# Waiting once per quad on TensorE in the edge pass of a four-layer graph network

## The diff under test

In `collect`, the waits for the one-hots, for DVE's weighed rows and for ACT's weighed rows are made only for the first item of a quad; the other three items of the quad keep only the wait for their bank. In `sums`, the wait for the places is made only in the first of the quad's two steps. The values waited for were the same for all items of a quad, and PE works in order. Nothing else differs.

```diff
@@ def sums(s):
                     q = s // 2
                     if 2 * s % G == 0:
                         tiles[2 * s // G] = item_tiles(pe, 2 * s, G)
-                    pe.wait_ge(places3_in[q % 2], 16 * (q // 2 + 1))
+                    if s % 2 == 0:
+                        pe.wait_ge(places3_in[q % 2], 16 * (q // 2 + 1))
                     if s >= 2:
                         pe.wait_ge(bent3, s - 1)
@@ def collect(t):
                     q = t // 4
-                    pe.wait_ge(onehots3_in[q % 4], 16 * (q // 4 + 1))
-                    pe.wait_ge(weighed3, q + 1)
-                    pe.wait_ge(beside3, q + 1)
+                    if t % 4 == 0:
+                        pe.wait_ge(onehots3_in[q % 4], 16 * (q // 4 + 1))
+                        pe.wait_ge(weighed3, q + 1)
+                        pe.wait_ge(beside3, q + 1)
                     if t >= 3:
                         pe.wait_ge(added3, t - 2)
```

## The computation

```python
s = x_l[src] + x_r[dst] + e_feat          # per edge, 4 heads x 64
s = jax.nn.leaky_relu(s, NEG_SLOPE)
alpha = jnp.einsum('ehc,hc->eh', s, att)
amax = jax.ops.segment_max(alpha, dst, num_segments=n)
ex = jnp.exp(alpha - amax[dst])
denom = jax.ops.segment_sum(ex, dst, num_segments=n)
alpha = ex / (denom[dst] + 1e-16)
out = jax.ops.segment_sum(alpha[..., None] * x_l[src], dst, num_segments=n)
```

## Where the time went without the edit

| | |
|---|---|
| median of 3 runs | 1789.33 us (1788.31 to 1792.52) |
| the profiled execution | 1784.24 us, span 1782.4 us |
| PE busy | 1409.4 us (79%), 8216 matmuls |
| DVE busy | 1352.5 us (76%) |
| ACT busy | 750.6 us (42%) |
| POOL busy | 997.0 us (56%) |

### One profiled run, no edit

How to read it: one execution, slowest core, us unless ns; L and a number is a source line. 1 busy time by engine, 2 the same in 40 slices (tenths; PEclk the granted TensorE clock), 3 DMA queues, 4 the chain that set the end, 5 groups by cost and what they waited for, 6 DMA issues and landing times. The chain is left out here.

```text
span 1782.4 us, 35999 instructions
## 1 busy us (share of the span) xinstructions
PE 1409.4 (79%) x8216; PEld 946.8 (53%) x8216; DVE 1352.5 (76%) x3436; ACT 750.6 (42%) x2366; POOL 997.0 (56%) x1049
## 2 busy tenths in 40 slices
PE   6487478567777787767756989999999999999887
PEld 6376365233333333333433556776777767677642
DVE  8799779455555555555848856999999999999777
ACT  4133266211121111111445724565556656556455
POOL 2464000677777777777027166777777777777300
PEclk9655558687777777686877989999999999999885
DMA  3597002687777777777244354666666666666332
GB/s 89 156 299 236 4 11 68 189 240 213 222 220 231 221 220 220 214 230 213 89 98 98 105 164 119 190 195 190 193 196 196 193 188 194 193 193 192 109 96 74
DMA packets 308877, 301.32 MB, mean 169 GB/s; under 512 B 167438, under 2 KB 233801, under 8 KB 308704
## 3 DMA queue, kind: packets, MB, share of 16 engines
q1 hardware_dynamic: 249424, 165.21, 31.5%
q0 software_dynamic: 43472, 117.09, 23.5%
q10 hardware_dynamic: 15808, 17.04, 2.9%
HBM read 223.98 MB, written 75.14 MB: 168 GB/s over the span
## 5 line engine op out<-in xcount | busy, mean ns | idle before, releaser
L1956 POOL DMA_INDIRECT arena<-l_table,src_idx x440 | 464.3, 1055 | 215.9 <-issue 99.9
L1216 POOL DMA_INDIRECT arena<-gcn_table,arena x416 | 397.8, 956 | 282.0 <-POOLq L1074 151.2
L1328 PE MATMUL banks<-arena,onehot 128*128 x880 | 364.1, 545 | 147.5 <-DVE onehot L1340 58.6
L1378 DVE TENSOR_TENSOR acc<-acc,banks 128x272 f32 x440 | 192.6, 438 | 209.6 <-PE banks L1328 202.7
L1328 PEld LDWEIGHTS banks<-arena,onehot 128*128 128x128 f32 x880 | 190.7, 248 | 293.4 <-issue 268.2
L2128 ACT ACTIVATE x<-banks 128x512 f32<-128x512 f32 (+1 forms) x233 | 138.2, 593 | 277.0 <-PE banks L2035 132.6
L1278 ACT ACTIVATE place_ring<-banks,ones 128x512 bf16<-128x512 f32 x110 | 75.6, 687 | 418.3 <-PE banks L1310 416.9
L2029 PE MATMUL banks<-xr_parts,place_ring 128*128 x1320 | 218.3, 276 | 17.0 <-DMA place_ring<-places_d 8.2
L2174 ACT ACTIVATE x<-arena,wbuf 128x64 f32<-128x64 f32 x880 | 222.3, 341 | 2.3 <-PE banks L2098 1.5
L2329 DVE TENSOR_TENSOR acc<-acc,banks 128x264 f32 x440 | 185.1, 421 | 29.1 <-DVE acc L2329 14.2
L2035 PE MATMUL banks<-arena,ident 128*128 128x260 f32 x660 | 199.4, 384 | 0.0
(11 more groups left out here) (397 smaller groups left out, 2263.8 us busy)
## 6 DMA issues: line engine op xcount, KB each, us to landing
onehots_d<-onehot SPq DMA_DIRECT2D x110, 256.0 KB, 2.8
onehot<-onehots_d SPq DMA_DIRECT2D x56, 256.0 KB
acc<-src_rows_d SPq DMA_DIRECT2D x55, 256.0 KB, 4.4
acc<-dst_rows_d SPq DMA_DIRECT2D x55, 256.0 KB, 5.2
places_d<-place_ring SPq DMA_DIRECT2D x110, 128.0 KB
place_ring<-places_d SPq DMA_DIRECT2D x110, 128.0 KB
place_ring<-attr_parts_d SPq DMA_DIRECT2D x440, 32.0 KB
x<-onehots_d SPq DMA_DIRECT2D x54, 256.0 KB
```

The source lines that it names most:

```text
L1216: pool.indirect_dma_start(edge_ring[:, e % ROWS_KEPT, 0:FEAT], None, gcn_table, bass.IndirectOffsetOnAxis(ap=edge_src[:, e:e + 1], axis=0) ...
L1328: pe.matmul(bank[u % ACC_BANKS][:, 0:GCN_COLS], onehot[:, u, :], edge_ring[:, bass.ds(slots_at[t % G], 1), :].rearrange("p a f -> p (a f)" ...
L1378: dve.tensor_tensor(into, into, bank[t % ACC_BANKS][:, 0:GCN_COLS], ALU.add).then_inc(added1, 1)
L1956: pool.indirect_dma_start(slots[:, t % SLOTS, :], None, l3_table, bass.IndirectOffsetOnAxis(ap=src_idx[:, t:t + 1], axis=0)).then_inc(rows ...
```

## Measured

The edit hardly moved the run time (-0.31%).

| | before | after |
|---|---|---|
| median | 1788.66 us (14 runs, 1782.82 to 1795.43) | 1782.14 us (14 runs, 1778.09 to 1785.22) |
| ratio | | 0.9969, 95% interval 0.9956 to 0.9982 |
| profiled execution, span | 1782.4 us | 1780.6 us |
| instructions in the span | 35999 | 35232 |

The change makes the kernel faster by 0.31% (5.5 us by the ratio, 3.2 to 7.9 us by its interval). The span of the profiled execution of before is one of that kernel's shortest, and in it the pass began 6.7 us earlier than in the one of after, so the two spans hide the gain; the pass alone (start of the first sum to start of the last add) takes 689.9 us before and 681.4 us after.

What follows compares the result with a forecast made beforehand. The prediction took DVE and PE, both near full in the pass, as the bound. Its one term, 0 to 2 us off the end with 1 us likely, gave 1788.3 us, in a range of 1781 to 1793 us.

Steps and rivals of the forecast that it cites:

- DVE and PE are both near full: In the pass from 1300 to 1500 us, DVE is busy 190.00 us of 200 and PE 188.64, at full granted clock.
- the 11.9 us that DVE waits for collects: DVE's waits for PE's collects, 6.6 us of them in one gap; an earlier PE could shorten only these.
- Satisfied waits cost at most 0.01 us a pair of collects: PE's sequencer works waits off while the array is busy; at most 0.01 us a pair, about 2 us over 220 pairs.
- The 20.1 us of PE's idle time charged to "issue": PE's idle time in 30 gaps of 0.67 us, 20.1 us in all, was called too coarse for such waits.
- 1,100 PE instructions: Count of what the diff removes: three waits from each of 330 collects and one from each of 110 sums.
- The waits stand in PE's path after late releases: Way to the other side: DVE gets back half of its 11.9 us, for 1783 us; faster by over 0.3% had 0.18.
- the prediction's own term: Dropped waits in PE's collects and sums take 0 to 2 us off the end, 1 us likely.

## Afterwards

### Why the time fell inside the predicted range although the cost of a wait was wrong

**The outcome and its main cause.** The kernel became 0.31% faster (ratio 0.9969, 0.9956 to 0.9982; 1788.66 to 1782.14 us). The prediction had given 1788.3 us as likeliest, in a range of 1781 to 1793 us, with 0.73 on "within 0.3%" and 0.18 on faster; the time fell just over the line, on the side of the smaller chance, and the gain was about five times the 1 us given as likely. The cause that the runs show is the load of 20 tile numbers, 1.36 us on PE's sequencer (the part of the engine that reads the program and issues its instructions). It stands once per group of 20 items, that is once in ten steps of two sums each, between a pair of collects and the next sum. While it runs, the sequencer starts nothing else, and the array works off the two collects' four matmuls, 0.89 us from the first to where the next would begin; then it stands still. The repeated waits of the second of these collects stood in front of the load and delayed it. In one group in two the load started 0.25 us after the first collect's matmul, and without them 0.02 us after; in the other it started 0.56 us before that matmul, and without them 0.70 us before. The stall behind the collects fell from 1.21 to 0.90 us in the one and from 0.47 to 0.27 us in the other. With the waits left out of the second collect ahead of each load alone (22 collects, 20 of them with a load behind; 43 of the 767 instructions that the change drops) the kernel took 1780.06 us, ratio 0.9969; with the change's other 724 dropped and those kept, 1783.96 us, ratio 0.9993.

The Trainium skill, "Perfetto Trace Analysis", section "Sequencer Loop", says that a sequencer pushes engine instructions into a queue but executes control instructions itself. The trace agrees: inside the loads of 1.36 us no wait and no register operation of PE's sequencer begins, only weight loads and matmuls that stand ahead of the load, and for the 20 loads with collects ahead of them the next sum's first matmul begins 0.27 to 0.43 us behind a load's end before the change and 0.27 us behind it after.

**DVE and PE are both near full, and an earlier PE can only shorten the 11.9 us that DVE waits for collects: right in its first half, wrong in its second.** Of the 0.51 us that the two stalls of 20 steps lost, 0.32 us reached the pace: a period of 20 steps went from 56.97 to 56.65 us. DVE's gaps before its adds of collected items are 9.4 us between steps 40 and 200, before and after. What was given back lies in front of its fills, the adds of source rows that DVE makes in one step of four, behind PE's sum. In one fill of five DVE had stood for PE's sum, by up to 0.22 us, less in another, and after the change not at all in both; a third still waits 0.25 to 0.38 us. In all, DVE's idle time before these 40 fills fell from 3.9 to 2.8 us by the records, and counting that a fill that need not wait begins some 0.08 us before the record of the add ahead of it ends, 2.2 us were given back. The prediction had priced the gaps in front of the adds, of which 9.6 us of 11.9 come in the drain (the stretch behind the last sum) and none between steps 40 and 200, and had left the fills out.

**Satisfied waits cost at most 0.01 us a pair of collects, since the sequencer works them off while the array is busy: right at the place where it was read, wrong as a rule for the pass.** The place was an ordinary one, and it reads the same after the change (0.89 us). The failed step is the generalisation from it to all 220 pairs: where a load follows the pair, the sequencer, and not the array, is what runs out of time, and there two wait instructions put the load 0.24 us later in one group and 0.14 us in the next. That made 2.5 us over the 160 steps from 40 to 200 (455.7 to 453.2 us); for all 20 loads with collects ahead of them the same pace gives an estimate of 3.2 us, where the prediction had 0 to 2 us for everything.

**The 20.1 us of PE's idle time charged to "issue" are not the waits' cost: right.** They were 20.9 us after the change. The row that carried the cost was another, 7.4 us of PE's idle time in nine gaps before the sums, which went to 4.7 us. It is put down to ACT's copy, but the copy that the sum waits for was done 1.7 us or more before the load's end at every load with collects ahead of it, and the sequencer's row of the load fills the gap. The prediction rested on no row of the sequencer.

**"1,100 PE instructions": too many.** The four waits of a collect stood in two wait instructions and on its weight load, so that three dropped waits are two instructions; with the 109 of the places it is 767 in all.

**The waits stand in PE's path after late releases, and DVE gets back half of its 11.9 us, for 1783 us (the prediction's way to a larger gain): half of it happened.** In one group in two the first collect ahead of the load is released late: ACT's copy of the shares ended at 1330.48 us and the collect's matmul began at 1330.73. But late releases without a load behind them cost nothing that shows, in the other groups the load already runs when the first collect begins, and DVE got its time back before its fills. That this path's 1783 us lies within 1 us of the measured 1782.14 us is luck, and without this path the prediction's own term, 0 to 2 us off 1789.33 us, would not have reached below 1787 us.

**What stays open.** Of the measured 5.5 us (3.2 to 7.9), 2.5 us between steps 40 and 200 are shown to come from the load, and some 3.2 us by the estimate for all loads. The rest isn't settled; the traces differ in the clock. In both traces of the kernel before, the drain had 13.7 us at the lower level and took 53.5 us; in both after the change it had 3.4 us and took 48.3 and 48.4 us. The same 20 us in the kernel before and after (busy times, then the granted clock, third from the end):

```profile
1675.00:1695.00 20.00, 16.54 (x53) 10.27 (x54) 11.52 (x27) 6.95 (x29) 0.00 (x0) 0.66 0.09 33
```

```profile
1675.00:1695.00 20.00, 16.74 (x78) 10.63 (x77) 14.95 (x33) 9.08 (x38) 0.00 (x0) 0.91 0.18 54
```

The level is 1.2 GHz for two thirds of the stretch before and a sixth of it after (13.7 and 3.4 us of 20, which make the mean of 0.66 and 0.91 of 2.4 GHz), and PE gets through 53 and 78 matmuls in about the same busy time. What PE did before the clock fell is alike in both, gaps of 1.88 and 1.15 us before, 1.84 and 1.21 us after:

```profile
1676.50 0.68 PE L2098 MATMUL banks<-x,onehot 128*128 128x264 f32 x2 [1.88 <-DVE acc L2329]
1677.02 0.38 PE L2044 MATMUL banks<-ident,loop_attr 128*16 128x128 f32 x2
1678.54 2.38 PE L2098 MATMUL banks<-x,onehot 128*128 128x264 f32 x6 [1.15 <-DVE x L2315]
```

```profile
1679.77 0.71 PE L2100 MATMUL banks<-x,onehot 128*128 128x264 f32 x2 [1.84 <-DVE acc L2331]
1680.32 0.38 PE L2045 MATMUL banks<-ident,loop_attr 128*16 128x128 f32 x2
1681.91 3.91 PE L2100 MATMUL banks<-x,onehot 128*128 128x264 f32 x8 [1.21 <-DVE x L2317]
```

It is not the waits in the drain: with them kept and the rest of the change made, the drain had 3.4 us at the lower level and took 48.3 us and the kernel 1781.82 us (ratio 0.9967). Nor is the short drain worth its 4 to 5 us in the time as a rule: with only the drain's waits dropped, the traced drain had 6.8 us at the lower level and took 49.3 us, and the kernel's time was that of before (1785.53 us, ratio 0.9994, 0.9981 to 1.0007). Part of it is given back early in the pass, where five of the six other traces of kernels with loads of twenty, but none of the two of before, had 3.4 us at the lower level and 0.8 to 1.9 us more in their first 40 steps than before. The three kernels with the earlier load have ratios of 0.9967 to 0.9969, the two without it 0.9993 and 0.9994; that difference, about 4.5 us with overlapping intervals, is the load's 2.0 to 2.6 us between steps 40 and 200, what the other steps add to it, and an unsettled rest.

### What to carry to other kernels

In this kernel a wait that was already satisfied cost next to nothing while PE's array had work ahead of it, and cost its time on the sequencer where the sequencer was the one behind: directly ahead of a register load, which the sequencer does itself. So price dropped waits not by their number but by the places where the sequencer does something long, and read the sequencer's own rows (the load, the wait instructions) there before a gap is put down to the engine that the profile names. Where such a load stands, look first at the few instructions in front of it: 43 instructions did here what 767 did, and the other 724 gave 0.5 us between steps 40 and 200. Making the load smaller is not a safe way out, as the loads of ten showed.

### What the runs showed of the hardware

- A load of 20 tile numbers into PE's registers takes 1.36 us (22 of them within 1356 and 1377 ns in the kernel before), and a load of ten is not half of it: 1.07 to 1.11 us at the start of a group and 2.41 to 2.43 us at its middle. Splitting the load made the kernel 2.3% slower (1827.09 us). What sets the two levels stayed open.
- A satisfied wait instruction of PE's sequencer is recorded with 51 ns, and ahead of a load the next instruction of the sequencer starts 0.11 to 0.13 us after it began (1330.748, 1330.854 and 1330.980 us for the two waits and the load at step 100). One such instruction can carry two waits, and one more rides on a weight load.
- With loads of twenty, stretches of 3.4 to 13.7 us at the lower clock level come at the start of the collects and in the drain; 13.7 us of it in the drain went with a drain of 53.5 us, 6.8 us with 49.3 us, 3.4 us with 48.3 or 48.4 us, and none with 48.4 us.
